# Four-direction scans: how delta is replicated, where the output passes run, when the slab is loaded, how many banks u has

### What does this kernel compute?

```python
xc = silu(dwconv3x3(xa, conv_w, conv_b))
xs = [by rows, by columns, both reversed]            # K = 4 directions
x_dbl = einsum('bkdl,kcd->bkcl', xs, xproj_w)         # dt (rank 6), B (8), C (8)
delta = softplus(dts + dt_b)
dA = exp(delta[..., None] * A)                        # 96 channels x 8 states
dBu = delta * Bs * xs
h = dA * h + dBu ; y = einsum('bkdn,bkn->bkd', h, C)  # along 4096 positions
y = y + Ds * xs ; ysum = sum of the four directions
out = (layernorm(ysum) * silu(z)) @ out_w
```

### Which lines change?

Delta leaves for HBM together with B and C as one tile `dbc`, and comes back replicated into SBUF (`delta_rep`) by four further transfers for each direction; the delta matmuls and their two banks are gone. The replicated u has three banks, one for each pair of groups, and dbx_even two; u is replicated for the next direction. The mean is subtracted by a matmul with (identity - 1/C); ScalarE copies and squares its result, GpSimd normalises, and ScalarE evicts the output, to which TensorE has added the residual. The slab for the next convolution is loaded in direction 1 of the block before. The ring of states has 6 instead of 8 places, and several small tiles are shared.

```diff
-    RING_H = 8
+    RING_H = 6
-        du = p.sb("du", [C, D, 2, T])
-        bc = p.sb("bc", [2 * N, 2, T])
+        dbc = p.sb("dbc", [C + 2 * N, 2, T])
+        du = p.sb("du", [C, D, T])
+        delta_rep = p.sb("delta_rep", [128, D, BLOCKS, T])
-        delta_rep = [p.ps(f"delta_rep{k}") for k in range(2)]
-        u_rep = [p.ps(f"u_rep{k}") for k in range(2)]
-        dbx_even = p.ps("dbx_even")
+        u_rep = [p.ps(f"u_rep{k}") for k in range(BLOCKS)]
+        dbx_even = [p.ps(f"dbx_even{k}") for k in range(2)]
...
-            def store_bc(k, count):
-                sp.wait_ge(s_bc, count)
-                sp.dma_start(bc_rows[k], bc[:, k % 2]).then_inc(s_bc_out, 16)
+            def store_rows(k, count):
+                sp.wait_ge(s_delta, count)
+                sp.dma_start(proj_rows[k], dbc[:, k % 2]).then_inc(s_out_rows, 16)
+            def spread(k, count):
+                sp.wait_ge(s_out_rows, count)
+                by_state = proj_rows[k, C:C + 2 * N].rearrange("(a n) t -> n a t", n=NB)
+                by_block = proj_rows[k, 0:C].rearrange("(b c) t -> c b t", c=32)
+                for n in range(NB):
+                    sp.dma_start(delta_rep[32 * n:32 * n + 32, k], by_block).then_inc(s_rep_d, 16)
...
             def body(n, has_conv, has_out, has_next):
-                if has_conv:
-                    sp.wait_ge(s_conv, done)
-                    load_slab(at)
...
+                    if k == 1 and has_conv:
+                        sp.wait_ge(s_conv, done_slab)
+                        load_slab(at_slab)
...
             def mean(f, image, r):
-                nc.tensor.matmul(pre[1][0:C], mean_w[:], Y[:, bass.ds(at, T)], start=True, stop=True
+                nc.tensor.matmul(pre[1][0:C], centre_w[:], Y[:, bass.ds(at, T)], start=True, stop=True
...
             def project_out(f):
                 pe.wait_ge(s_yg, f + 1)
-                nc.tensor.matmul(pre[1][0:C], w_out[:], xm[:], start=True, stop=True).then_inc(s_out, 1)
+                if residual is not None:
+                    pe.wait_ge(s_xres, 16 * (f + 1))
+                    nc.tensor.matmul(pre[1][0:C], ident[:], xres[:], start=True, stop=False)
+                nc.tensor.matmul(pre[1][0:C], w_out[:], xm[:], start=residual is None, stop=True).then_inc(s_out, 1)
...
-                        if s % 2 == 0 and (s + 4 < G or has_next or k + 1 < D):
-                            if s + 4 == G:
-                                pe.wait_ge(s_delta, j + 2)
-                            pe.wait_ge(s_dA, q + 2)
-                            rep_delta(k if s + 4 < G else (k + 1) % D, (s // 2 + 2) % BLOCKS)
-                        if s % 2 == 1 and (s + 3 < G or has_next or k + 1 < D):
-                            if s + 3 == G:
+                        if s % 2 == 1 and (has_next or k + 1 < D):
+                            if s == 1:
                                 pe.wait_ge(s_du, j + 2)
                             pe.wait_ge(s_scan, q + 1)
-                            rep_input(k if s + 3 < G else (k + 1) % D, (s + 3) // 2 % BLOCKS)
+                            rep_input((k + 1) % D, s // 2)
...
             def square(f):
-                act.wait_ge(s_xm, f + 1)
-                nc.scalar.activation(sq[:], xm[:], ACT.Square).then_inc(s_sq, 1)
+                act.wait_ge(s_mean, f + 1)
+                wait(act, s_out, f)
+                wait(act, s_xh, f)
+                nc.scalar.activation(xm[:], pre[1][0:C], ACT.Copy).then_inc(s_xm, 1)
+                nc.scalar.activation(sq[:], pre[1][0:C], ACT.Square).then_inc(s_sq, 1)
+            def evict_out(f):
+                act.wait_ge(s_out, f + 1)
+                wait(act, s_store, 16 * f)
+                if residual is None:
+                    nc.scalar.activation(xo[:, :, 1:HW + 1], split(pre[1][0:C]), ACT.Copy).then_inc(s_xo, 1)
+                else:
+                    nc.scalar.activation(xres[:], pre[1][0:C], ACT.Copy).then_inc(s_xo, 1)
...
-                        act.wait_ge(s_rep_d, BLOCKS * j + s // 2 + 1)
+                        if s == 0:
+                            act.wait_ge(s_rep_d, 64 * (j + 1))
                         wait(act, s_scan, q - 3)
-                        nc.scalar.activation(dA[:, (2 * k + s) % 4], delta_rep[(BLOCKS * k + s // 2) % 2][:], ACT.Exp,
+                        nc.scalar.activation(dA[:, (2 * k + s) % 4], delta_rep[:, k, s // 2], ACT.Exp,
                                              scale=a_neg[:, at:at + 1]).then_inc(s_dA, 1)
...
-                        if has_out and k == 2 and s == 2:
-                            centre(f, *values(dve, f // CH % 2, f % CH))
-                        if has_out and k == 3 and s == 0:
-                            normalise(f)
-                        if has_out and k == 3 and s == 5:
-                            finish(f)
...
+            def normalise(f):
+                pool.wait_ge(s_xm, f + 1)
+                pool.wait_ge(s_rstd, f + 1)
+                pool.tensor_tensor(xm[:], xm[:], sq[:], ALU.mult).then_inc(s_xh, 1)
...
+                        if has_out and k == 2 and s == 5:
+                            normalise(f)
                         if has_out and k == 3 and s == 2:
                             gate(f)
```

More of the change, by code:

```diff
@@ L849, in ss2d_phase @@
         gather = p.sb("gather", [128, 32])
+        ident = p.sb("ident", [C, C])
+        centre_w = p.sb("centre_w", [C, C])
         mean_w = p.sb("mean_w", [C, C])
@@ L853, in ss2d_phase @@
         zin = p.sb("zin", [C, ROWS, P2])
-        xres = p.sb("xres", [C, T])
+        xres = p.sb("xres", [C, T]) if residual is not None else None
         xc = p.sb("xc", [C, 2 * L])
         Y = p.sb("Y", [C, 2 * L])
-        sp_abs = p.sb("sp_abs", [C, T])
-        sp_exp = p.sb("sp_exp", [C, T])
         sp_ln = p.sb("sp_ln", [C, T])
         sp_relu = p.sb("sp_relu", [C, T])
-        du = p.sb("du", [C, D, 2, T])
-        bc = p.sb("bc", [2 * N, 2, T])
+        dbc = p.sb("dbc", [C + 2 * N, 2, T])
+        du = p.sb("du", [C, D, T])
+        delta_rep = p.sb("delta_rep", [128, D, BLOCKS, T])
         BC_rep = p.sb("BC_rep", [128, D, 4, T])
         hs = p.sb("hs", [128, RING_H, T])
+        x_dt, w_dt = (hs[0:R, v, 0:D * C].rearrange("r (k c) -> r k c", c=C) for v in range(2))
         prod = p.sb("prod", [128, RING_P, T])
@@ L870, in ss2d_phase @@
         sq = p.sb("sq", [C, T])
-        rstd = p.sb("rstd", [C, T])
-        xo = p.sb("xo", [C, ROWS, P2])
-        delta_rep = [p.ps(f"delta_rep{k}") for k in range(2)]
-        u_rep = [p.ps(f"u_rep{k}") for k in range(2)]
-        dbx_even = p.ps("dbx_even")
+        xo = xm if residual is not None else p.sb("xo", [C, ROWS, P2])
+        u_rep = [p.ps(f"u_rep{k}") for k in range(BLOCKS)]
+        dbx_even = [p.ps(f"dbx_even{k}") for k in range(2)]
         y = p.ps("y", (C, T))
@@ L918, in staggered @@
                         step(t - lag)
-        NW = 12
+        NW = 13
+        s_diag = p.sem("diag")
         PRE = 3
@@ L1019, in body @@
                         (f + 1) // CH * P2 * P2 + (f + 1) % CH * ROWS * P2 + P2, f, f + 1)
-                    at_out = values(sp, at + P2)[0]
+                    at_out, stored = values(sp, at + P2, 16 * f)
                     if residual is not None:
-                        wait(sp, s_xo, done)
+                        wait(sp, s_store, stored)
                         load_out(at_res)
@@ L1046, in load_residual @@
                 if e < 4:
-                    wait(sp, s_xo if v == 0 else s_sz, TAIL)
+                    wait(sp, s_store if v == 0 else s_sz, 16 * TAIL if v == 0 else TAIL)
                 else:
@@ L1071, in _ @@
             pe.wait_ge(s_set, 4)
+            pe.wait_ge(s_diag, 1)
             pe.wait_ge(s_wconv, 1)
@@ L1105, in project_out @@
                 pe.wait_ge(s_yg, f + 1)
-                nc.tensor.matmul(pre[1][0:C], w_out[:], xm[:], start=True, stop=True).then_inc(s_out, 1)
-            def rep_delta(k, c):
-                nc.tensor.matmul(delta_rep[(BLOCKS * k + c) % 2][:], sel[:, c], du[:, k, 0], start=True, stop=True
-                                 ).then_inc(s_rep_d, 1)
+                if residual is not None:
+                    pe.wait_ge(s_xres, 16 * (f + 1))
+                    nc.tensor.matmul(pre[1][0:C], ident[:], xres[:], start=True, stop=False)
+                nc.tensor.matmul(pre[1][0:C], w_out[:], xm[:], start=residual is None, stop=True).then_inc(s_out, 1)
             def rep_input(k, c):
-                nc.tensor.matmul(u_rep[(BLOCKS * k + c) % 2][:], sel[:, c], du[:, k, 1], start=True, stop=True
+                nc.tensor.matmul(u_rep[c][:], sel[:, c], du[:, k], start=True, stop=True
                                  ).then_inc(s_rep_u, 1)
@@ L1192, in _ @@
             pe.wait_ge(s_du, 1)
-            for c in range(2):
-                rep_delta(0, c)
+            for c in range(BLOCKS):
                 rep_input(0, c)
@@ L1203, in _ @@
                     pe.wait_ge(s_sz, TAIL + e - 1)
```

(30 more changed lines are left out.)

84 lines of the change are left out of this document (41 added, 43 removed).

### What does the profiler show before the change?

The page is one execution under the profiler, slowest core; times in us unless marked ns, Lnnn a source line. Parts: engine busy times, 40 slices in busy tenths (PEclk is TensorE's granted clock), DMA queues, the critical chain, the costliest instruction groups (busy, mean ns, idle before and its releaser), DMA issues. The chain is left out here.

```text
span 8695.3 us, 106513 instructions
## 1 busy us (share of the span) xinstructions
PE 6918.3 (80%) x18992; PEld 2411.2 (28%) x18992; DVE 6648.0 (76%) x7701; ACT 5164.0 (59%) x10686; POOL 5442.0 (63%) x4360
## 2 busy tenths in 40 slices
PE   7777887678778846888888877888888876889776
PEld 2222222122222212222222222222222222446332
DVE  6999999699999972888888993888888994532536
ACT  6777767577777743556666664556666664221556
POOL 5888888588888832677777872777777871000415
PEclk8888888788888867899999998999999998995788
DMA  4444344344434443333333432334333432374322
GB/s 92 102 94 108 94 103 106 72 100 97 109 95 102 107 111 86 76 79 92 87 83 83 94 83 58 80 80 95 90 86 86 98 88 63 129 234 121 96 59 74
DMA packets 439606, 824.00 MB, mean 95 GB/s; under 512 B 51879, under 2 KB 119836, under 8 KB 434268
## 3 DMA queue, kind: packets, MB, share of 16 engines
q1 hardware_dynamic: 439324, 821.20, 39.0%
HBM read 669.22 MB, written 151.79 MB: 94 GB/s over the span
## 5 line engine op out<-in xcount | busy, mean ns | idle before, releaser
L600 POOL TENSOR_TENSOR mamba_prod<-mamba_hs,mamba_BC_rep 128x512 f32<-128x512 f32 x1536 | 1933.2, 1272 | 389.4 <-DVE mamba_hs L552 359.0
L552 DVE TENSOR_TENSOR_SCAN mamba_hs<-mamba_dA,mamba_carry,mamba_dbx 128x512 f32<-128x512 f32 x1152 | 1463.8, 1271 | 0.0
L1550 POOL TENSOR_TENSOR scan_a_prod<-scan_a_hs,scan_a_BC_rep 128x512 f32<-128x512 f32 x768 | 980.8, 1277 | 475.1 <-DVE scan_a_hs L1476 378.3
L1550 POOL TENSOR_TENSOR scan_b_prod<-scan_b_hs,scan_b_BC_rep 128x512 f32<-128x512 f32 x768 | 980.6, 1277 | 467.9 <-DVE scan_b_hs L1476 375.3
L491 ACT ACTIVATE mamba_dA<-mamba_delta_rep,mamba_a_neg 128x512 f32<-128x512 f32 x1536 | 1090.2, 711 | 133.1 <-DVE mamba_hs L552 131.9
L539 DVE TENSOR_TENSOR mamba_dbx<-mamba_u_rep,mamba_BC_rep 128x512 f32<-128x512 f32 x1152 | 788.8, 685 | 326.2 <-PE mamba_u_rep L314 144.4
L282 PE MATMUL mamba_pre<-mamba_h,mamba_w_conv 96*96 96x512 f32 x1024 | 585.2, 712 | 329.2 <-POOL mamba_tails L568 279.2
L1857 POOL TENSOR_TENSOR ffn_sq<-ffn_xm 96x512 f32<-96x512 f32 x64 | 66.3, 1036 | 1156.0 <-DVE ffn_xm L1825 1146.5
L314 PE MATMUL mamba_u_rep<-mamba_du,mamba_sel 96*128 96x512 f32 x768 | 493.9, 730 | 160.8 <-DVE mamba_hs L552 153.6
L1322 ACT ACTIVATE scan_a_dA<-scan_a_delta_rep,scan_a_a_neg 128x512 f32<-128x512 f32 x768 | 519.0, 678 | 153.5 <-PE scan_a_delta_rep L1109 139.6
L1322 ACT ACTIVATE scan_b_dA<-scan_b_delta_rep,scan_b_a_neg 128x512 f32<-128x512 f32 x768 | 519.0, 678 | 148.3 <-PE scan_b_delta_rep L1109 134.4
(11 more groups left out here) (369 smaller groups left out, 14018.5 us busy)
## 6 DMA issues: line engine op xcount, KB each, us to landing
mamba_BC_rep<-bc_units SPq DMA_DIRECT2D x256, 512.0 KB, 10.3
scan_a_BC_rep<-bc_rows SPq DMA_DIRECT2D x512, 256.0 KB, 5.0
scan_b_BC_rep<-bc_rows SPq DMA_DIRECT2D x512, 256.0 KB, 4.9
mamba_delta_rep<-delta_units SPq DMA_DIRECT2D x512, 192.0 KB, 3.6
delta_units<-mamba_delta SPq DMA_DIRECT2D x128, 192.0 KB, 6.8
by_n<-fin_res SPq DMA_DIRECT2D x32, 768.0 KB, 3.3
fmid_src<-by_n SPq DMA_DIRECT2D x32, 768.0 KB, 6.2
by_k<-fmid_res SPq DMA_DIRECT2D x32, 768.0 KB, 4.3
```

Source lines behind the costliest of these rows:

```text
L552: nc.vector.tensor_tensor_scan(hs[:, s % RING_H], dA[:, s % RING_A], dbx_bank(s)[:], carry[:, bass.ds(at, 1)], op0=ALU.mult, op1=ALU.add). ...
L600: pool.tensor_tensor(prod[:, (G * u + s) % RING_P], hs[:, s % RING_H], BC_rep[:, u, QUADS + s % QUADS], ALU.mult).then_inc(s_prod, 1)
L1550: pool.tensor_tensor(prod[:, (G * k + s) % RING_P], hs[:, (G * k + s) % RING_H], BC_rep[:, k, 2 + s % 2], ALU.mult).then_inc(s_prod, 1)
```

### How long did it take before?

| | |
|---|---|
| median of 3 runs | 8701.9 us (8682.01 to 8725.95) |
| the profiled execution's own time | 8697.11 us |
| its span | 8695.3 us |
| busy, share of the span | PE 80%, DVE 76%, ACT 59%, POOL 63% |
| DMA | 824.00 MB, mean 95 GB/s |
| mean granted clock of TensorE | 0.87 |

### Faster or slower?

Change in run time: -5.8%.

The kernel with the change takes 8214.6 us, median of four runs (8100.55 to 8222.04), against 8692.24 us (8682.01 to 8725.95), also of four: a ratio of 0.9419, 95% interval 0.9387 to 0.9451. Now and then an execution of any of these kernels is some 1.4% shorter at a higher granted clock (8100.55 us at 0.851, the other three at 0.843 to 0.844), so this ratio lies a little under that of the two medians, 0.9451. The profiled execution took 8214.04 us, its span is 8212.3 us. The two scan loops account for all of it. From the start of the first scan to that of the last, scan_a takes 1550 us where it took 1805 us, and scan_b 1569 us where it took 1798 us: 255 and 229 us, together 485 us, and the spans differ by 483 us.

A forecast was written before the change was run, and what follows sets the result against it. VectorE was taken to set the pace, held by in-order TensorE: its 47.1 us floor plus 3.4 us made 50.5 us a block, 7.5 us less; over 64 blocks 480 us, less some 20 us, gave 8240 us, range 8110 to 8480.

The forecast's parts named there:

- VectorE sets the pace and waits for in-order TensorE's u: Scan loops: VectorE busy 49.1 us of a 58.0 us block, idle 8.9 us, 4.6 us of it waiting for replicated u.
- the wait for the carry would mostly go: Scan loops: VectorE's 2.6 us a block waiting for ScalarE's carry copy, behind delta matmuls, counted in idle time mostly going.
- The floor of VectorE at 47.1 us a block: Scan loops: three VectorE passes of about 0.65 us leave, 2 us a block, so its floor is 47.1 us.
- TensorE at about 36 us a block: Scan loops: 12 delta replications, 14.1 us a block, leave TensorE, whose busy time falls from 50.3 to about 36 us.
- 3.4 us a block for the new chains and for transfers: Scan loops: allowance of 3.4 us a block for the GpSimd, ScalarE and TensorE chain and transfers, giving 50.5 us a block.
- the 7.5 us: Scan loops: predicted gain per block, to 50.5 us from 58.0 us, taken over 64 blocks as 480 us.
- the 20 us taken off for start and tail: Whole kernel: some 20 us subtracted from the 480 us gain for start and tail.
- The slab: Scan loops: the slab no longer makes TensorE wait; no separate size given.
- Transfers as the rival: Scan loops: spreading at about 165 GB/s, share 0.72, fails to keep up; 60 us a block, 8830 us; slower 0.07.
- The warning taken from the mamba loop: Mamba loop: VectorE already waits 57.7 us in 500 for replicated rows, cited as a sign that spreading may not keep up.

### Why the time was forecast right, and where its steps were not

The cause of the measured outcome: before the change TensorE, working in order, handed VectorE the replicated u too late, 4.9 us of a 57.4 us block; after it, 0, in a block of 49.2 us. That is the largest part of the 8.2 us a block. Another 2.6 us are VectorE's own busy time, which fell from 48.8 to 46.2 us: three output passes are gone, and the even products overlap the scans. What takes the wait for u away is the lead that the third bank gives, each replication issued some four groups ahead: with u on two banks again and delta still by transfer, 3.1 us a block of that wait come back and the kernel loses 170 us. The lighter TensorE pays by another way: with the delta matmuls' work put back and three banks for u, VectorE still does not wait for u, but the kernel loses 114 us: by the waits, ScalarE gets TensorE's other results later and VectorE its carry. (Both are counted against the kernel with one bank for the even products, 8329.9 us.) All of it holds only while the slab is loaded early: loaded at the start of its own block it costs 393 of the 478 us.

**That VectorE sets the pace and waits for in-order TensorE's u** was right: that wait went from 42.7 us in 500 to nothing. The kernel before with its output passes alone taken off VectorE shows the same: less work on VectorE, and 116 us more, because its wait for u grew to 77.4 us in 500.

**That the wait for the carry would mostly go**, 2.6 us a block in the forecast's rows, was wrong. From 3800 to 4300 us it is 2.9 us a block after, where it was 2.2 us. The forecast took it to be behind the delta matmuls. The trace shows one wait in each block with a convolution, at its 14th scan, just after ScalarE has stood up to 3.8 us for the convolution's last matmuls and loaded two tables, and none of that kind in blocks without a convolution. The delta matmuls do lengthen it, through the convolution's matmuls behind them: 46.9 us in 500 with their work put back against 25.9 us without, both with one bank for the even products. But their going did not end it. The output passes that the change moved are not what keeps it: with them back on VectorE it is longer still, 36.7 us against 29.8 us. Why it is no shorter than before the change stays open.

**The floor of VectorE at 47.1 us a block** was too high: it is 46.2 us. The forecast removed three passes and left the rest as it was. The second bank for the even products lets the product overlap the scan ahead of it, 1.77 us from scan to scan and not 1.98 us. With one bank put back VectorE is busy 47.3 us a block, close to the forecast's floor, and the kernel takes 115 us more. The diff shows the bank and the looser wait; the prediction priced neither.

**TensorE at about 36 us a block** was too low: it is busy 40.5 us, as its remaining matmuls got slower (the pieces of the y sums from 620 to 711 ns), in a stretch with a lower granted clock. The sum of the forecast did not use that figure.

**3.4 us a block for the new chains and for transfers** was about the idle time that came, 49.2 us less 46.2 us, but not for its reason: 2.9 of these 3.0 us are the wait for the carry that the forecast had going. The full block came to 49.2 us instead of the forecast's 50.5 us, a gain of 8.2 us and not 7.5 us. Against that, the 7.5 us, taken from blocks that do everything, were multiplied by all 64, while the last eight of each scan, without a convolution, gained only 5.0 us (scan_a) and 4.3 us (scan_b). The mean block went from 56.4 to 48.4 us in scan_a and from 56.2 to 49.0 us in scan_b, 7.6 us on average. And the 20 us taken off for start and tail were not there: the loops gained 485 us, the whole execution 483 us. So the mechanism was right in the main, and that 8240 us lies only 25 us from 8214.6 us is in part luck: a carry wait that stayed filled the place left for new costs, an overlap was not seen, and blocks that gain less were counted as full ones.

**The slab** was named in half a sentence, as a wait of TensorE that goes. The trace before shows next to no such wait, once 8.5 us in all of scan_a. But with everything else of the change and the slab loaded at the start of its block again, the kernel takes 8607.5 us, 393 us more. As its queue shows, it is then issued 5.2 us after the block's first scan and not 1.0 us, behind the transfers of delta, and lands after 6.6 us and not 3.8 us, and TensorE stood up to 8.6 us for it. By the trace before, the early load had little to gain by itself (no run tried it alone); it is what keeps the delta transfers from costing most of what they bring. The slab was just in time in the old kernel too: with only the output passes moved it was issued 3.7 us after the first scan, TensorE stood some 2 us a block for it, and the kernel was 116 us slower. The forecast's sum would have been the same for a change without the early load, and far off.

**Transfers as the rival**: the forecast had a share of 0.72 at 165 GB/s, and 0.78 at 180 GB/s were measured, in a loop that also ran faster. In 3800 to 4300 us VectorE waits for no transfer; it does at the start of scan_a, 89.7 us in one wait, where it stood 86.3 us for the first u before. The warning taken from the mamba loop, an untouched phase whose VectorE waited 57.7 us in 500 for a transfer, was weak: in the trace after, the same loop waits 85.8 us instead of 83.7 us in all, but puts 78.5 us of it down to TensorE. Which of two semaphores came last by a hair says little.

**The shorter ring of states**, 6 places instead of 8, was priced by nobody and put back in no run. The trace after shows VectorE waiting for GpSimd to free a place 0.6 us in all of scan_b and never in scan_a.

The single losses (170, 114, 115, 152 and 393 us) sum to 944 us, twice the 478 us gained. They are no shares: each was measured with the rest in place, and they overlap.

### What carries over to other kernels?

In a ring of in-order engines a late result costs only if it has no lead, so list for each thing that an engine hands on how many steps ahead it is made; giving one of them a lead (u) leaves the next without one (y) exposed. A change that adds transfers to a queue makes every other transfer of that queue later, in issue and in landing: look for one that was just in time. And do not price a part of a change by a run of it alone in the old kernel without a look at what it delays: the output passes off VectorE, worth 152 us in the new kernel, cost 116 us in the old one, because there they made a transfer late that the full change loads early.

### What did the runs show of the hardware?

TensorE's granted clock fell as it had less to do. In 3800 to 4300 us the mean is 0.94 before, with 1125 matmuls, and 0.91 after, with 1075. It is 0.95 with the delta matmuls' work put back (1205 matmuls), 0.83 with the output passes back on VectorE (994), and 0.81 with the late slab (914), where TensorE stands several microseconds in each block. Each is a mix of the two levels, 1.2 and 2.4 GHz. The Trainium skill's page TensorE: Matmul & The Clock Gate, section What's actually happening, says that how busy the engine has been of late sets its clock; these means agree.

The pieces of the y sums took 620 ns before and 711 ns after, those of u 643 and 697 ns. So of the work taken off TensorE a part came back as slower matmuls: it is busy 412.0 us of 500 after, against 436.3 us, while 122 us of delta matmuls are gone and 17% more blocks pass. The clock is not all of it: at 0.95, with the matmuls put back, the y sums still took 666 ns and u 658 ns. What the rest is stays open.

ScalarE's exponential of a 128x512 tile takes 711 ns from SBUF and 678 ns from a PSUM bank, so delta in SBUF costs it 0.8 us a block.
